# Four places for rounded weights and four buffers for landing pieces, in place of three and six

## The chip, the cores and the metric

The kernel runs on one core of one Trainium2 chip. The metric is the device time of one execution in microseconds (us), a median over runs.

## The reference

Each of 8 sequences x[n] of 512 rows and 2048 columns is multiplied with one of 16 weight matrices, chosen by an id, and the product is added to x. Each row of the sum is then scaled by one plus a gate: its mean over the first `length` columns goes through a convolution with 5 taps over the rows and a sigmoid.

```
w = weight[adapter_ids]                        # (8, 2048, 2048)
x = x + einsum('bsi,boi->bso', x, w)           # (8, 512, 2048)
y = einsum('bet,bt->be', x, mask) / length     # mean over the first `length` columns
gate = sigmoid(conv1d(y, conv_w, padding=2))   # over the rows e
out = x + x * gate[:, :, None]
```

## The kernel before

**Tiling.** The output columns of a batch are cut into 4 chunks of 512, and two chunks make a pair, so there are 16 pairs, n = 0 to 15; odd pairs end a batch. All matmuls are in float32r. To keep float32's accuracy each operand is split into a rounded part (hi) and a remainder (lo), and a product is hi*hi + lo*hi + hi*lo. Half of the contraction is computed plainly: 8 units C(c, u) of 24 matmuls each per pair. The other half is computed as a 2 by 2 block product by Strassen's scheme in Winograd's form, with 7 products instead of 8: 14 units P(r, v) of 12 matmuls each per pair. `ORDER` is the order of the 22 units of a pair; pair 0 and pair 15 have orders of their own.

**The way of a weight.** Weights and x come from memory in pieces of 512 KB. A piece lands in one of the `RAWS` buffers `raw[s % RAWS]`, where s is the piece's number in the list `pieces`. VectorE transposes it ("turns" it, `turn`, L434) into `wcl` (plain weights), `wblk` (blocks) or `xs` (x), and counts the semaphore `turned`. ScalarE rounds a unit into the ring: `round_w` (L810) writes `ring_hi[g % RING]`, where g is the unit's number. POOL (L1049) or VectorE (L516) makes the remainder `ring_lo[g % RING]`; units of products 1, 5 and 3 are VectorE's, the rest POOL's (in pair 0, products 5 and 6 are VectorE's). TensorE multiplies with the hi part (L1112, L1114; L1148, L1150) and then with the lo part (L1121; L1156) and counts `unit_used`.

**The two waits that the numbers set.** A unit is rounded when the unit `RING` before it has been used:

```
if g >= RING:
    act.wait_ge(unit_used, g - RING + 1)
```

A piece is loaded when the piece `RAWS` before it has been turned (L304; for the first 12 pieces ScalarE issues half of each, L790, behind the same wait):

```
if s >= RAWS:
    sp.wait_ge(turned, s - RAWS + 1)
```

**Order.** Every engine's order is written out by hand. SP's queue holds the loads of pieces in the order of `pieces`, and among them the loads of the residual into `x1` (`load_residual`, L320), 2 MB each. In pair 0 the first of these stands between pieces 21 and 22. ScalarE's order at the start mixes its halves of the first pieces with the casts of x (`round_plain_x`, L818) and of weights: the halves of pieces 4 and 5 stand ahead of the cast of C(0, 0), those of 6 and 7 ahead of the cast of x group 1, that of 8 ahead of C(0, 1), those of 9, 10 and 11 ahead of the casts of x groups 2 and 3. VectorE's order in pair 0 is: the head's turns with the remainders of x between them (L475), four block turns (pieces 8 to 11), four turns of x blocks (12 to 15) with steps of the convolution's band between them, the sums of x blocks (L493), eight block turns (16 to 23), and then the first addition out of PSUM (L555, `add_cl22`), for which TensorE waits before product 1. In an odd pair that is not the last, it turns four plain and two block pieces of the next batch's x in a row, two more a little later, then four block pieces of the next pair's weights (`turn_blocks`), makes one addition, and turns four plain pieces (`turn_plain`). In the even pair behind it come the means, two more sets of four turns with sums of x between them, the remainders of product 1 (`lo_w`) and the differences of weight blocks (`make_t`, L521).

Of the kernel before, what the change touches and what calls it, by code (L numbers as in the profile page):

```python
# [41 lines left out]
              ("C", 1, 1), ("C", 1, 2), ("P", 3, 0), ("P", 3, 1), ("C", 1, 3), ("P", 7, 0), ("P", 7, 1),  # L42
              ("P", 4, 0), ("P", 4, 1)]
UNITS = len(ORDER)
RING = 3

ON_DVE = [("P", r, v) for r in (1, 5, 3) for v in range(2)]

# [25 lines left out]
def lora_gate_program(nc, x, adapter_ids, lengths, weight, conv_w, out):  # L74
# [9 lines left out]
    N = B * PAIRS  # L84
    PAIR_COLS = 2 * ROWS
    ZS = 4
    RAWS = 6
    LOAD_INC = 16 * QUADS
    BAND_STEPS = 1 + 2 * (TAPS - 1)
    SETUP_STEPS = BAND_STEPS + 12 + 2 * (CHUNKS - 1)  # L90
# [36 lines left out]
    def unit(n, u):  # L127
        return UNITS * n + order(n).index(u)
# [41 lines left out]
    with ExitStack() as ctx:  # L170
        def sb(name, shape, dt=F32):
            return ctx.enter_context(nc.sbuf_tensor(name, shape, dt))

        def sem(name):
            return ctx.enter_context(nc.semaphore(name))
# [7 lines left out]
        xc_lo = sb("xc_lo", [P, 8, ROWS], F32R)  # L183
        ring_hi = sb("ring_hi", [P, RING, 2 * ROWS], F32R)
        ring_lo = sb("ring_lo", [P, RING, 2 * ROWS], F32R)
        wblk = sb("wblk", [P, 4, 4, ROWS])
        wcl = sb("wcl", [P, 8, ROWS])
        raw = [sb(f"raw{i}", [P, ZS, HALF]) for i in range(RAWS)]
        x1 = sb("x1", [P, ST, D])
# [25 lines left out]
        setup_steps = sem("setup_steps")  # L215
        raw_loaded = [sem(f"raw_loaded{i}") for i in range(RAWS)]
        turned = sem("turned")
# [53 lines left out]
        def unit_source(n, u):  # L271
            if n == 0 and u[:2] == ("C", 1):
                return wblk_half(2 + u[2] // 2, u[2] % 2)
            if u[0] == "C":
                return wcl[:, 2 * u[2]:2 * u[2] + 2, :].rearrange("p k o -> p (k o)")
            return wblk_half(SLOT_OF[u[1]], u[2])

        def raw_part(s, q, source):
            runs = source.shape[-1]
            return raw[s % RAWS][BLK * q:BLK * (q + 1)].rearrange("p c i -> p (c i)").rearrange("p (c i) -> p c i", i=runs)  # L280

# [14 lines left out]
        def _(sp):  # L296
            sp.dma_start(ids[:, :], adapter_ids.rearrange("(a n) -> a n", a=1)).then_inc(ids_loaded, 16)

            def load(name, source):
                s = PIECE[name]  # L300
                if s >= RAWS:
                    sp.wait_ge(turned, s - RAWS + 1)
                for q in range(QUADS // 2 if s < HEAD else QUADS):
                    sp.dma_start(raw_part(s, q, source), source[:, q].rearrange("n b c i -> (n b) c i")  # L304
                                 ).then_inc(raw_loaded[s % RAWS], 16)

# [81 lines left out]
        def _(dve):  # L388
# [124 lines left out]
            def lo_w(n, u):  # L513
                g = unit(n, u)
                dve.wait_ge(hi_ready, g + 1)
                nc.vector.tensor_tensor(ring_lo[:, g % RING, :], unit_source(n, u),  # L516
                                        ring_hi[:, g % RING, :].bitcast(F32), ALU.subtract).then_inc(lo_dve, 1)

# [265 lines left out]
        def _(act):  # L784
# [11 lines left out]
            def round_w(n, u):  # L796
                g = unit(n, u)
                if g >= RING:
                    act.wait_ge(unit_used, g - RING + 1)
                if n == 0 and u[:2] == ("C", 0):  # L800
# [486 lines left out]
```

## Time and profile before

| | |
|---|---|
| median of three runs | 1351.36 us (1351.2 to 1352.58) |
| profiled execution | 1352.55 us, its span 1350.8 us |
| TensorE busy | 1320.3 us, 98% of the span |
| VectorE busy | 1099.2 us, 81% |
| POOL busy | 873.2 us, 65% |
| ScalarE busy | 589.8 us, 44% |
| mean granted TensorE clock | 0.996 |
| moved by DMA | 236.15 MB, 175 GB/s over the span |

The span runs from the first to the last instruction. An engine's busy time is the union of its instructions; matmuls overlap one another, so that a busy share of 98% says that TensorE hardly ever stood still, not that it ran at its peak. Lines (L434) are those of the kernel below.

### The profile page before, as it was taken

The page shows a single profiled execution, that of the slowest core. Times are in us where ns is not written, and L with a number is a line of the kernel's source. Part 1 is how long each engine was busy: PE and PEld are TensorE (multiplying, and loading weights), DVE is VectorE, ACT ScalarE, POOL GpSimd, SP SyncE. Part 2 cuts the span into 40 slices and gives each one's busy share as a digit, 9 for nine tenths or more (in the row PEclk, how much of TensorE's full clock was granted, in tenths as well). Part 3 has the DMA queues.
Part 4 walks back from the last instruction along what each step waited for, and adds up shares of the span by engine and source line. Part 5 has one row for each costly group of instructions (what it writes and reads, how often), then busy time and mean ns, then how long its engine had stood idle before and what let it go on. Part 6 is the DMA issues. An engine that isn't in the chain of part 4 may idle for free.

```text
span 1350.8 us, 18328 instructions
## 1 busy us (share of the span) xinstructions
PE 1320.3 (98%) x5814; PEld 1087.1 (80%) x5814; DVE 1099.2 (81%) x898; ACT 589.8 (44%) x716; POOL 873.2 (65%) x572
## 2 busy tenths in 40 slices
PE   6989999999999999999999999999999999999996
PEld 5768887888888888888888888888888888888884
DVE  6897999769987599866998669985899759997554
ACT  3343454433554345532455334553345433454434
POOL 4964678637767377674686647776486754967453
PEclk9999999999999999999999999999999999999998
DMA  9939568865779567793777928679297793787303
GB/s 235 254 72 255 145 165 245 209 134 125 189 218 231 112 152 198 214 231 80 181 196 226 225 59 204 203 215 223 63 200 205 214 207 77 173 245 205 81 0 125
DMA packets 210403, 236.15 MB, mean 175 GB/s; under 512 B 30082, under 2 KB 193922, under 8 KB 210306
## 3 DMA queue, kind: packets, MB, share of 16 engines
q1 hardware_dynamic: 194850, 202.46, 63.3%
q10 hardware_dynamic: 15456, 32.52, 6.6%
q8 instruction: 46, 0.75, 0.3%
q14 instruction: 51, 0.42, 0.1%
HBM read 201.33 MB, written 33.55 MB: 174 GB/s over the span
## 4 chain that ended last, share of the span: by engine, by line
PE 82%; DVE 10%; issue 3%; DMA 2%; SPq 2%; ACTq 1%; ACT 0%; DVEq 0%
PE psum L1112 15%; PE psum L1114 14%; PE psum L1121 14%; PE psum L1148 13%; PE psum L1150 12%; PE psum L1156 12%; DMA raw<-weight 2%; SPq L304 2%; DVE x L555 2%; DVE wblk L521 1%; DVE ring_lo L516 1%; DVE xs L434 1%; DVE wblk L434 1%; DVE xs L493 1%; DVE wcl L434 1%
## 5 line engine op out<-in xcount | busy, mean ns | idle before, releaser
L1049 POOL TENSOR_TENSOR ring_lo<-wcl,ring_hi 128x512 fp32r<-128x512 f32 x248 | 356.8, 1464 | 371.6 <-ACT ring_hi L810 371.6
L1049 POOL TENSOR_TENSOR ring_lo<-wblk,ring_hi 128x512 fp32r<-128x512 f32 x268 | 440.7, 1672 | 86.9 <-ACT ring_hi L810 86.8
L1112 PE MATMUL psum<-ring_hi,xc_hi 128*128 128x512 f32 x1024 | 401.8, 392 | 12.5 <-ACT ring_hi L810 11.7
L810 ACT CAST ring_hi<-wblk 128x1024 fp32r<-128x1024 f32 x228 | 239.3, 1054 | 385.9 <-PE psum L1156 187.3
L1114 PE MATMUL psum<-ring_hi,xc_lo 128*128 128x512 f32 x1024 | 400.0, 391 | 0.0
L1148 PE MATMUL psum<-ring_hi,xs 128*128 128x512 f32 x888 | 347.0, 391 | 1.5 <-DVE x L555 1.5
L1150 PE MATMUL psum<-ring_hi,xs 128*128 128x512 f32 x888 | 345.8, 389 | 0.0
L1121 PE MATMUL psum<-ring_lo,xc_hi 128*128 128x512 f32 x1024 | 255.4, 389 | 0.0
L555 DVE TENSOR_TENSOR x<-psum,x 128x1024 f32<-128x1024 f32 x146 | 173.9, 1207 | 86.4 <-PE psum L1156 74.5
L810 ACT CAST ring_hi<-wcl 128x1024 fp32r<-128x1024 f32 x124 | 130.3, 1051 | 256.7 <-PE psum L1121 138.7
L1156 PE MATMUL psum<-ring_lo,xs 128*128 128x512 f32 x888 | 238.2, 390 | 3.6 <-POOL ring_lo L1049 3.0
L1112 PEld LDWEIGHTS psum<-ring_hi,xc_hi 128*128 128x128 f32 x1024 | 193.0, 189 | 55.2 <-ACT ring_hi L810 12.6
L1114 PEld LDWEIGHTS psum<-ring_hi,xc_lo 128*128 128x128 f32 x1024 | 193.2, 189 | 39.5
L1121 PEld LDWEIGHTS psum<-ring_lo,xc_hi 128*128 128x128 f32 x1024 | 192.3, 188 | 39.9
L521 DVE TENSOR_TENSOR wblk<-wblk 128x1024 f32<-128x1024 f32 x128 | 216.8, 1712 | 3.7
L1156 PEld LDWEIGHTS psum<-ring_lo,xs 128*128 128x128 f32 x888 | 166.2, 188 | 40.4 <-POOL ring_lo L1049 4.2
L1148 PEld LDWEIGHTS psum<-ring_hi,xs 128*128 128x128 f32 x888 | 166.7, 188 | 39.3 <-DVE x L555 2.6
L1150 PEld LDWEIGHTS psum<-ring_hi,xs 128*128 128x128 f32 x888 | 166.8, 188 | 34.1
L516 DVE TENSOR_TENSOR ring_lo<-wblk,ring_hi 128x1024 fp32r<-128x1024 f32 x94 | 122.1, 1311 | 79.0 <-ACT ring_hi L810 79.0
L434 DVE STREAM_TRANSPOSE wcl<-raw 128x1024 f32<-128x1024 f32 x124 | 143.8, 1210 | 31.1 <-POOL ring_lo L1049 24.1
L434 DVE STREAM_TRANSPOSE wblk<-raw 128x1024 f32<-128x1024 f32 x132 | 152.9, 1211 | 7.8 <-DMA raw<-weight 7.2
L869 ACT ACTIVATE junk<-x 128x512 bf16<-128x512 f32 x96 | 60.5, 630 | 48.2 <-DVE x L555 43.0
(57 smaller groups left out, 611.7 us busy)
## 6 DMA issues: line engine op xcount, KB each, us to landing
raw<-weight SPq DMA_DIRECT2D x1008, 128.0 KB, 4.1
x<-x SPq DMA_DIRECT2D x32, 1024.0 KB, 6.1
raw<-x SPq DMA_DIRECT2D x248, 128.0 KB, 4.2
out<-x ACTq DMA_DIRECT2D x28, 1024.0 KB, 5.9
out<-x SPq DMA_DIRECT2D x6, 512.0 KB, 3.6
raw<-weight ACTq DMA_DIRECT2D x16, 128.0 KB, 8.7
raw<-x ACTq DMA_DIRECT2D x8, 128.0 KB, 7.0
out<-x SPq DMA_DIRECT2D x2, 384.0 KB, 3.2
```

The lines of the kernel that those rows point to most:

```text
L434: nc.vector.transpose(to.rearrange("p t (c b) -> p t c b", b=BLK), raw[s % RAWS][:, :, :].rearrange("p c i -> p (c i)").rearrange("p (c t ...
L516: nc.vector.tensor_tensor(ring_lo[:, g % RING, :], unit_source(n, u), ring_hi[:, g % RING, :].bitcast(F32), ALU.subtract).then_inc(lo_dve, 1)
L521: nc.vector.tensor_tensor(wblk_half(to, v), wblk_half(a, v), wblk_half(c, v), ALU.subtract).then_inc(t_made, 1)
L555: nc.vector.tensor_tensor(part_of, psum[:, acc], part_of, ALU.add).then_inc(acc_read, 1)
L810: nc.scalar.copy(ring_hi[:, g % RING, :], unit_source(n, u)).then_inc(hi_ready, 1)
L1049: last = nc.gpsimd.tensor_tensor(ring_lo[:, g % RING, half], unit_source(n, u)[:, half], ring_hi[:, g % RING, half].bitcast(F32), ALU.subt ...
L1112: nc.tensor.matmul(acc, xc_hi[:, 2 * w + k, rows], hi, start=first(t) and k == 0, stop=False, skip_group_check=True)
L1114: nc.tensor.matmul(acc, xc_lo[:, 2 * w + k, rows], hi, start=False, stop=False, skip_group_check=True)
L1121: mm = nc.tensor.matmul(acc, xc_hi[:, 2 * w + k, rows], ring_lo[:, g % RING, k * ROWS:(k + 1) * ROWS], start=False, stop=last and k == 1, ...
L1148: nc.tensor.matmul(psum[:, acc, h, :], xs[:, hi, 2 * v + j, rows], w_hi, start=first and v == 0 and j == 0, stop=False, skip_group_check=True)
L1150: nc.tensor.matmul(psum[:, acc, h, :], xs[:, lo, 2 * v + j, rows], w_hi, start=False, stop=False, skip_group_check=True)
L1156: mm = nc.tensor.matmul(psum[:, acc, h, :], xs[:, hi, 2 * v + j, rows], ring_lo[:, g % RING, j * ROWS:(j + 1) * ROWS], start=False, stop=v ...
```

## The change

Two numbers change. `RING` sizes `ring_hi` and `ring_lo` (8 KB a place and partition together) and the wait of `round_w`. `RAWS` sizes the list of landing buffers (4 KB each) with their semaphores, and the waits of `load` and `load_head`. The memory taken stays the same. No instruction is added, removed or moved.

```
-RING = 3
+RING = 4
...
-    RAWS = 6
+    RAWS = 4
```

## Rows read from the trace of the kernel before

**Rows 1.** Busy time by stretch: stretch, length, busy us (x instructions) per engine, clock, DMA, GB/s.
```profile
60.00:80.00 20.00, 18.25 (x76) 13.60 (x76) 18.94 (x16) 8.13 (x9) 7.87 (x6) 1.00 0.75 156
80.00:100.00 20.00, 17.04 (x73) 13.18 (x72) 20.00 (x17) 7.94 (x11) 19.66 (x11) 1.00 0.17 43
281.60:363.20 81.60, 81.60 (x364) 67.70 (x364) 69.22 (x59) 31.39 (x38) 52.65 (x34) 1.00 0.59 134
```
**Rows 2.** Waits of TensorE, whole span: waited for; total us, times, longest.
```profile
PE psum L1156 <- POOL ring_lo L1049: 3.0, 2, 1.5
```
**Rows 3.** Timeline of ScalarE, pair 0: start us, us, instruction, [idle before <-releaser].
```profile
10.62 1.04 ACT L810 CAST ring_hi<-wcl 128x1024 fp32r<-128x1024 f32 x1 [2.89 <-DVE wcl L434]
...
16.08 4.78 ACTq L790 DMA_DIRECT2D raw<-weight  x6
20.90 2.00 ACT L818 CAST xc_hi<-xs 128x1024 fp32r<-128x1024 f32 x2 [3.92 <-issue]
...
78.26 2.00 ACT L810 CAST ring_hi<-wblk 128x1024 fp32r<-128x1024 f32 x2 [3.48 <-DVE wblk L521]
```
**Rows 4.** Timeline of the SP queue: pair 0, then pair 3.
```profile
22.03 9.54 SPq L304 DMA_DIRECT2D raw<-x  x16
...
44.74 0.95 SPq L320 DMA_DIRECT2D x<-x  x2
...
314.58 3.63 SPq L304 DMA_DIRECT2D raw<-x  x8
```
**Rows 5.** Timeline of VectorE, pair 0.
```profile
23.02 1.25 DVE L434 STREAM_TRANSPOSE wcl<-raw 128x1024 f32<-128x1024 f32 x1 [1.01 <-DMA raw<-weight]
24.18 2.32 DVE L475 TENSOR_TENSOR xc_lo<-xs,xc_hi 128x1024 fp32r<-128x1024 f32 x2
26.42 4.62 DVE L434 STREAM_TRANSPOSE wblk<-raw 128x1024 f32<-128x1024 f32 x4
30.96 1.20 DVE L434 STREAM_TRANSPOSE xs<-raw 128x1024 f32<-128x1024 f32 x1
...
42.76 7.93 DVE L493 TENSOR_TENSOR xs<-xs 128x1024 f32<-128x1024 f32 x4
50.61 6.86 DVE L434 STREAM_TRANSPOSE wblk<-raw 128x1024 f32<-128x1024 f32 x6
...
62.18 1.25 DVE L434 STREAM_TRANSPOSE wblk<-raw 128x1024 f32<-128x1024 f32 x1 [1.02 <-DMA raw<-weight]
```
**Rows 6.** Busy time by stretch while the residual loads.
```profile
53.00:54.00 1.00, 1.00 (x6) 0.81 (x5) 1.00 (x1) 0.00 (x0) 1.00 (x2) 1.00 1.08 430
```
**Rows 7.** Timeline of TensorE: product 1 in pairs 0 and 4.
```profile
64.59 0.51 PE L1148 MATMUL psum<-ring_hi,xs 128*128 128x512 f32 x1 [0.74 <-DVE x L555]
...
381.16 0.39 PE L1148 MATMUL psum<-ring_hi,xs 128*128 128x512 f32 x1
```
**Rows 8.** Timeline of VectorE: pair 1, then pair 3 into pair 4.
```profile
128.93 1.25 DVE L434 STREAM_TRANSPOSE wcl<-raw 128x1024 f32<-128x1024 f32 x1 [0.92 <-DMA raw<-weight]
...
307.23 1.23 DVE L555 TENSOR_TENSOR x<-psum,x 128x1024 f32<-128x1024 f32 x1 [1.94 <-PE psum L1156]
...
313.32 6.86 DVE L434 STREAM_TRANSPOSE xs<-raw 128x1024 f32<-128x1024 f32 x6
...
335.92 4.61 DVE L434 STREAM_TRANSPOSE wblk<-raw 128x1024 f32<-128x1024 f32 x4
...
341.56 4.60 DVE L434 STREAM_TRANSPOSE wcl<-raw 128x1024 f32<-128x1024 f32 x4
...
381.26 1.21 DVE L516 TENSOR_TENSOR ring_lo<-wblk,ring_hi 128x1024 fp32r<-128x1024 f32 x1
```
**Rows 9.** Loads of pieces, 310 to 330 us (by line), 335 to 350 us (one line).
```profile
raw<-x SPq DMA_DIRECT2D x8, 128.0 KB, 3.2
...
L304 SPq DMA_DIRECT2D raw<-weight x25: 316/317/319, 337.3 to 349.6; - x25
...
DMA to landing us min/median/max: 2.6/3.7/4.7
```

## The prediction

> **What bounds the kernel now.** The stretches of the span come first [rows 1]: a whole pair from 281.6 us on keeps TensorE busy for all of its 81.60 us, while between 60 and 100 us it lacks 1.75 and 2.96 us. So the kernel is bound by TensorE, and what the change can give back lies in the first pair: of those 4.7 us, 3.0 are waits for POOL's remainders [rows 2]. Second comes the question how near another engine is to setting the pace. VectorE is it. In an odd pair it waits 1.94 us for TensorE at 307.23 us and from there works with hardly a pause through the turns of x and of the next pair's weights [rows 8]. The remainder for the second half of product 1 of the next pair (pair 4) starts at 381.26 and ends at 382.47 us [rows 8]; TensorE begins that unit at 381.16 us [rows 7], does eight matmuls at 0.227 us (81.60 us over 360), and wants the remainder at 382.97. The slack is 0.5 us after 75 us of VectorE's work. What stops VectorE in this stretch stops TensorE.
>
> **The fourth place of the ring.** It removes one wait: ScalarE's rounding of a unit waits for the unit four back, not three. It adds no instruction. Of TensorE's waits after the first matmul only those 3.0 us for POOL come through the ring, at product 7 of pair 0 [rows 2]. POOL's run there starts with product 3, and ScalarE rounds (P, 6, 1) and (P, 3, 0) together at 78.26 us, after 3.48 us of waiting for VectorE's difference [rows 3], not for a place. A fourth place doesn't move that start. I take 0; the bounds are 0 and -4.7 us (all idle time of 60 to 100 us), and +3 us, these waits once more, if POOL's earlier work slows VectorE's.
>
> **Four landing pieces: the start.** Piece s now waits for the turn of piece s-4, not s-6. Pieces 0 to 11 are issued half by SP, half by ScalarE, and on ScalarE each wait holds what stands behind it: casts. Piece 11 stands ahead of the casts of x groups 2 and 3 and now waits for piece 7, turned from 23.02 to 24.27 us [rows 5]. Its two issues take 0.80 us each (4.78 over 6, [rows 3]), so the casts start at 25.9, not 20.90 us [rows 3], and take 1.0 each; VectorE's two remainders (2.32 us for two, [rows 5]) end at 29.1, and the block turns start there, not at 26.42. The first ends at 30.3, which lets piece 12 go: four issues at 0.60 us (9.54 over 16, [rows 4]), the last at 32.1, landed 3.2 us later [rows 9] at 35.3. It was turned from 30.96 us on [rows 5]: 4.3 us lost. The three behind it have 2 to 4 us of band steps between them and follow. ScalarE's issue of piece 5 (wait for piece 1) also delays the first cast of weights, at 10.62 us [rows 3], by some 1 us, and the second by more; TensorE gets 2 to 3 us late, which the next step covers.
>
> Then eight pieces in a row, 16 to 23. Before, six lay ready at 50.61 us, and the last was turned at 62.18 + 1.25 = 63.43 us [rows 5]. While VectorE made its sums (42.76 to 50.61, [rows 5]) the queue went on loading: pieces 20 and 21, then 2 MB of residual, issued at 44.74 us [rows 4]. Now four lie ready and the queue stands until piece 16 is turned: 50.61 + 4.3 + 1.2 = 56.1 us. The four issues of piece 20 (0.317 us each, [rows 9]) end their wait at 57.1; it lands 3.7 us after the last [rows 9], 60.8; piece 21 comes 2.17 us later (where turns wait for loads, 0.92 of waiting and 1.25 of turn, [rows 8]), 63.0; the residual, 2.1 MB at 430 GB/s [rows 6], takes 4.9 us, 67.9; pieces 22 and 23 land at 70.1 and 72.2 and the turn ends at 73.5. That is **10.1 us** late. TensorE has nothing to cover it: product 1 already waited 0.74 us at 64.59 [rows 7] for the very addition that follows this turn. Bounds: 6 us (the cast chain costs nothing), 13 us (landing at 4.7 us, the longest of rows 9, at each of three steps).
>
> **Four landing pieces: the handovers.** In the seven odd pairs with a successor VectorE has two bursts longer than four. First, six pieces of x from 313.32 us, 6.86 us long [rows 8]. The fifth now waits for the first's turn; today SP's eight issues at that point begin at 314.58 and take 3.63 us, 0.454 each [rows 4]. Fifth: last issue 315.94, landed at 319.1; VectorE is ready for it at 313.32 + 4 x 1.143 = 317.9. Sixth: 2.17 later, 321.3, turned at 322.4, not 320.18: 2.2 us lost. Second, four block pieces from 335.92, one addition, four plain pieces from 341.56 to 346.16 [rows 8]. The fifth's last issue is three issues after 337.3 (SP's first issue there, just behind the first turn, [rows 9]), 338.25; landed 341.95, then 344.1, 346.3, 348.5 at 2.17 us a piece; the last turn ends at 349.7: 3.5 us lost. Together 5.7 us, less the slack of 0.5: **5.2 us** of TensorE per handover. After each, VectorE waits for TensorE again (the 1.94 us of rows 8 recur), so the next handover starts afresh: 7 x 5.2 = 36.4 us. The other bursts of four are over 5 us apart and cost nothing by the same working.
>
> Bounds of a handover: landing at 2.6 us, the shortest of rows 9, and pieces at SP's pace of 4 x 0.317 = 1.27 us leave 1.3 us at the x burst and nothing at the other, 0.8 after the slack; landing at 4.7 us gives 3.7 + 4.5 - 0.5 = 7.7 us. I take 5.2, since the period of 2.17 us comes from turns that waited for just such pieces. The seven give 6 to 54 us.
>
> One rule speaks against that sum. Rows 9 show 3.2 and 3.7 us from issue to landing for 128 KB. The Trainium skill, "DMA: Bandwidth & Descriptors", section "Anatomy of one DMA", fits about 2.0 us plus the bytes over 436 GB/s, for the software path; that is 2.3 us by its figures, an estimate from that page. By it a handover would lose under 1 us and the kernel end near 1364; by the rows it loses 5.2. These loads go by hardware queues, and the rows are this kernel's own, so I hold to them.
>
> **Sum.** 10.1 + 36.4 = 46.5 us on the profiled execution's 1352.55 us (span 1350.8 and 1.75 around it) is 1399; on the median of the three runs, 1351.36 (the profiled one lies 1.2 above it), 1397.9. I say 1398.
>
> **Rivals.**
> *Only the start pays.* The handovers are covered: TensorE's clock, gate and ring leave VectorE room there, or the landings are at the short end. For it: the bound of 0.8 us, and the idle time that VectorE has elsewhere in a pair. Against: hardly a pause between 307 and 382 us. 10 + 7 x 0.8 gives 1367, with nothing at the handovers 1361; I put it at 1364. The Trainium skill's fit of a transfer, above, would end here too.
> *The place pays and the pieces don't matter* (the other side). Place: product 7 of pair 0. If a place, not the difference, holds ScalarE's rounding at 78.26 us, POOL starts a unit sooner, and the 4.7 us go: 1346.7. It decides if, besides, fewer than 4.7 us of loads become visible, that is if pieces 20 to 23 land before VectorE asks, for which the queue would have to land four pieces and 2 MB in about 7 us. Rows 6 against it.
> *Nothing visible.* Gain and loss within 0.2%: the start at its lower bound, 6 us, against 4.7 us: 1352.
> *More than the sum.* At each stall POOL and VectorE fall further behind each other, or landing takes 4.7 us: 13 + 54 us, 1418.
>
> **How the numbers follow.** Both losses as worked out: 0.61 (its own range 1376 to 1412). Only the start: 0.20. More: 0.09. Faster: 0.05. Nothing: 0.05. A change under 0.2% (2.7 us) can't be told from none here. Slower is 0.61 + 0.20 + 0.09 = 0.90, same 0.05, faster 0.05. The range runs from the case of the start alone to near the upper bounds: 1362 to 1415, which leaves out the last three cases.
>
> **What would show it.** Right: TensorE's wait at product 1 of pair 0 grows from 0.74 to some 8 us behind VectorE's addition; VectorE's turns of plain weights get waits for loads of about 1 us apiece in every odd pair; TensorE's busy time in the two-pair cycle falls under its span by about 5 us, once per two pairs. Wrong: the waits for loads appear but TensorE's do not (slack that I missed), or the later pairs have no waits for loads (landings at the short end), or TensorE's 3.0 us for POOL are gone and nothing else grew.

## The result, and the profile after

The changed kernel took 1447.0 us (median of four runs, 1436.4 to 1448.5) against 1351.7 us for the kernel before on the same chip: a ratio of 1.069, 95% interval 1.067 to 1.071. It is slower, as forecast, but by 95 us and not by 46: the time lies outside the range. In a later set of five runs it took 1440.5 us (1439.3 to 1444.5), a ratio of 1.065. The profiled execution took 1446.19 us with a span of 1444.4 us, 93.6 us more than the one of before.

The stretches come first again. Columns as in [rows 1].

```profile
60.00:80.00 20.00, 7.88 (x32) 6.13 (x31) 7.05 (x7) 4.54 (x6) 9.17 (x8) 0.72 1.00 251
281.60:363.20 81.60, 81.60 (x361) 67.46 (x360) 56.05 (x45) 30.36 (x40) 48.70 (x35) 1.00 0.63 149
```

Between 60 and 80 us TensorE lacks 12.1 us, not 1.75. The long stretch is still full: by now the work is some 30 us late, so that the next handover reaches TensorE behind its end. VectorE worked for 56 us in it, not 69.

Next, what TensorE waited for in the whole changed kernel (total us, times, longest). [Rows 2] answers to the last line.

```profile
PE psum L1112 <- DVE x L555: 34.0, 8, 6.2
PE psum L1156 <- DVE ring_lo L516: 20.1, 7, 4.2
...
PE psum L1148 <- DVE x L555: 12.1, 1, 12.1
...
PE psum L1156 <- POOL ring_lo L1049: 2.2, 2, 1.4
```

The waits for POOL fell by 0.8 us. The 0.74 us at product 1 of pair 0 [rows 7] became 12.1 us, and two waits for VectorE, 0.2 and 0.5 us in the kernel before, grew: 34.0 us for its additions, 33.3 of them ahead of the first unit of an even pair, and 20.1 us for its remainders, 16.5 of them at product 1. (13.6 us for ScalarE lie at the start: 11.95 and 1.66 us, against 11.7 before.)

Why VectorE is late in pair 0, in its timeline [rows 5]:

```profile
46.56 6.82 DVE L493 TENSOR_TENSOR xs<-xs 128x1024 f32<-128x1024 f32 x4
53.31 4.61 DVE L434 STREAM_TRANSPOSE wblk<-raw 128x1024 f32<-128x1024 f32 x4
59.01 1.25 DVE L434 STREAM_TRANSPOSE wblk<-raw 128x1024 f32<-128x1024 f32 x1 [1.09 <-DMA raw<-weight]
61.77 1.25 DVE L434 STREAM_TRANSPOSE wblk<-raw 128x1024 f32<-128x1024 f32 x1 [1.51 <-DMA raw<-weight]
73.43 1.25 DVE L434 STREAM_TRANSPOSE wblk<-raw 128x1024 f32<-128x1024 f32 x1 [10.42 <-DMA raw<-weight]
75.69 1.25 DVE L434 STREAM_TRANSPOSE wblk<-raw 128x1024 f32<-128x1024 f32 x1 [1.01 <-DMA raw<-weight]
```

and on the SP queue, where in [rows 4] both residual loads had gone out at 44.74 us:

```profile
38.10 20.40 SPq L304 DMA_DIRECT2D raw<-weight  x24
58.55 0.95 SPq L320 DMA_DIRECT2D x<-x  x2
```

Four turns, then four waits. The third, for piece 22, is the longest that VectorE has for a load: in the queue this piece stands behind 2 MB of residual, which went out 13.8 us later than before.

A handover (pair 3 into pair 4), where [rows 8] had six turns of x and four of plain weights without a pause:

```profile
343.93 4.60 DVE L434 STREAM_TRANSPOSE xs<-raw 128x1024 f32<-128x1024 f32 x4
349.61 1.25 DVE L434 STREAM_TRANSPOSE xs<-raw 128x1024 f32<-128x1024 f32 x1 [1.07 <-DMA raw<-x]
352.05 1.25 DVE L434 STREAM_TRANSPOSE xs<-raw 128x1024 f32<-128x1024 f32 x1 [1.20 <-DMA raw<-x]
...
354.33 3.44 DVE L516 TENSOR_TENSOR ring_lo<-wblk,ring_hi 128x1024 fp32r<-128x1024 f32 x2
...
376.02 1.25 DVE L434 STREAM_TRANSPOSE wcl<-raw 128x1024 f32<-128x1024 f32 x1 [0.17 <-DMA raw<-weight]
378.92 1.25 DVE L434 STREAM_TRANSPOSE wcl<-raw 128x1024 f32<-128x1024 f32 x1 [1.65 <-DMA raw<-weight]
381.18 1.25 DVE L434 STREAM_TRANSPOSE wcl<-raw 128x1024 f32<-128x1024 f32 x1 [1.01 <-DMA raw<-weight]
383.44 1.25 DVE L434 STREAM_TRANSPOSE wcl<-raw 128x1024 f32<-128x1024 f32 x1 [1.02 <-DMA raw<-weight]
384.61 2.32 DVE L555 TENSOR_TENSOR x<-psum,x 128x1024 f32<-128x1024 f32 x2
```

2.27 us at x and 3.85 us at the plain weights, and then TensorE, which waited for the second of the two additions from 384.61 us on (it ends at 386.93):

```profile
387.08 0.76 PE L1112 MATMUL psum<-ring_hi,xc_hi 128*128 128x512 f32 x1 [5.43 <-DVE x L555]
```

Where the time went along the span is read by setting the start of each TensorE unit against the start of the same unit in the kernel before. Product 1 of pair 0 began at 78.10 us, not 64.59: 13.5 us late. At the first unit of a pair, how late it is:

| unit | changed kernel | with small stores (below) |
|---|---|---|
| pair 0, product 7 | 12.5 | 12.9 |
| pair 2 | 24.3 | 26.1 |
| pair 4 | 36.5 | 32.9 |
| pair 6 | 46.0 | 39.2 |
| pair 8 | 60.3 | 48.1 |
| pair 10 | 69.2 | 56.1 |
| pair 12 | 79.7 | 64.0 |
| pair 14 | 88.1 | 72.3 |
| last product of pair 15 | 93.5 | 74.1 |

So 12.5 us are the start. Then pair 1 adds 9.4 us (21.9 at its unit C(1, 2), which began at 163.58 us before and at 185.49 after); in the six profiles with four places it adds 7.2 to 9.5. Then the seven handovers with what follows them give 72.5 us, 10.4 each where 5.2 were forecast; the last 0.9 us come back.

### The profile page after: what moved, and what is told of

Its sections match the earlier page's. It is cut to its first block and busy times, and to the rows that moved or that the text cites. A ratio compares the mean times of both kernels' runs of the same rounds, so it can differ in the third digit from the quotient of the medians.

```text
span 1444.4 us, 18327 instructions
## 1 busy us (share of the span) xinstructions
PE 1350.0 (93%) x5814; PEld 1106.6 (77%) x5814; DVE 1097.1 (76%) x898; ACT 584.6 (40%) x716; POOL 862.4 (60%) x572
## 3 DMA queue, kind: packets, MB, share of 16 engines
q1 hardware_dynamic: 194850, 202.46, 56.1%
## 5 line engine op out<-in xcount | busy, mean ns | idle before, releaser
L1049 POOL TENSOR_TENSOR ring_lo<-wcl,ring_hi 128x512 fp32r<-128x512 f32 x248 | 374.6, 1538 | 460.0 <-ACT ring_hi L810 460.0
L1049 POOL TENSOR_TENSOR ring_lo<-wblk,ring_hi 128x512 fp32r<-128x512 f32 x268 | 419.1, 1593 | 97.9 <-ACT ring_hi L810 96.8
L1112 PE MATMUL psum<-ring_hi,xc_hi 128*128 128x512 f32 x1024 | 409.4, 400 | 47.6 <-DVE x L555 34.0
L1114 PE MATMUL psum<-ring_hi,xc_lo 128*128 128x512 f32 x1024 | 406.9, 397 | 0.0
L1148 PE MATMUL psum<-ring_hi,xs 128*128 128x512 f32 x888 | 351.9, 396 | 12.3 <-DVE x L555 12.1
L1150 PE MATMUL psum<-ring_hi,xs 128*128 128x512 f32 x888 | 350.9, 395 | 0.0
L1112 PEld LDWEIGHTS psum<-ring_hi,xc_hi 128*128 128x128 f32 x1024 | 197.8, 193 | 93.0 <-issue 36.0
L1156 PE MATMUL psum<-ring_lo,xs 128*128 128x512 f32 x888 | 244.7, 398 | 22.3 <-DVE ring_lo L516 20.1
L434 DVE STREAM_TRANSPOSE wcl<-raw 128x1024 f32<-128x1024 f32 x124 | 150.3, 1232 | 92.9 <-DMA raw<-weight 92.6
L521 DVE TENSOR_TENSOR wblk<-wblk 128x1024 f32<-128x1024 f32 x128 | 208.1, 1645 | 3.7
L1148 PEld LDWEIGHTS psum<-ring_hi,xs 128*128 128x128 f32 x888 | 169.9, 191 | 51.3 <-DVE x L555 14.7
L1150 PEld LDWEIGHTS psum<-ring_hi,xs 128*128 128x128 f32 x888 | 169.9, 191 | 35.8
```

The source lines that it names most:

```text
L434: nc.vector.transpose(to.rearrange("p t (c b) -> p t c b", b=BLK), raw[s % RAWS][:, :, :].rearrange("p c i -> p (c i)").rearrange("p (c t ...
L521: nc.vector.tensor_tensor(wblk_half(to, v), wblk_half(a, v), wblk_half(c, v), ALU.subtract).then_inc(t_made, 1)
L1049: last = nc.gpsimd.tensor_tensor(ring_lo[:, g % RING, half], unit_source(n, u)[:, half], ring_hi[:, g % RING, half].bitcast(F32), ALU.subt ...
L1112: nc.tensor.matmul(acc, xc_hi[:, 2 * w + k, rows], hi, start=first(t) and k == 0, stop=False, skip_group_check=True)
L1114: nc.tensor.matmul(acc, xc_lo[:, 2 * w + k, rows], hi, start=False, stop=False, skip_group_check=True)
L1148: nc.tensor.matmul(psum[:, acc, h, :], xs[:, hi, 2 * v + j, rows], w_hi, start=first and v == 0 and j == 0, stop=False, skip_group_check=True)
```

## Experiments

**Which of the two edits?** Three places, as before, with four landing pieces; and with five.

```diff
-RING = 4
+RING = 3
-    RAWS = 4
+    RAWS = 4          # 5 in the second kernel
```

> Three places, four landing pieces: the change without its first half. If the whole loss is that of the landing pieces and the fourth place of the ring does nothing, the time is that of the changed kernel, 1447 us, within 5 us. If the fourth place gave something back, it is longer by that much, up to 4.7 us for the first pair or some us for each of seven handovers (1452 to 1480). If the fourth place does harm, by putting POOL's work beside VectorE's, it is shorter, 1400 to 1440.

> Three places, five landing pieces. By the working of the prediction (one piece lands per 2.2 us, 3 to 4 us after its last issue) a burst of six or eight turns then lacks some 1 us at its end, which the 2.1 us of slack at the first plain unit of the next pair hide; the start loses some 6 to 9 us because the residual still comes ahead of the last pieces. So 1357 to 1365. If the loss goes with the number of pieces in flight as such, half of it stays: about 1400.

Measured: 1433.4 us with four pieces (1428.0 to 1440.7; ratio 1.061, 1.057 to 1.065) and 1375.6 us with five (1373.7 to 1376.7; ratio 1.017, 1.016 to 1.019). Four landing pieces alone carry some 82 of the 95 us. The fourth place gives nothing back. The fifth buffer is worth more than the sixth: with five, 24 us are lost, with four, 82. With five VectorE's turns of plain weights wait for loads for 20.0 us, 22 times; in the changed kernel, 92.6 us and 71 times. The forecast for five was too low by 11 to 19 us.

**Start or handovers?** Six landing buffers in both, but a piece waits for the turn of the fourth one back either in pieces 0 to 39 or from piece 40 on (three places).

```diff
+    def depth(s):
+        return 4 if s < 40 else RAWS       # the second kernel: RAWS if s < 40 else 4
-                if s >= RAWS:
-                    sp.wait_ge(turned, s - RAWS + 1)
+                if s >= depth(s):
+                    sp.wait_ge(turned, s - depth(s) + 1)
```

(the same on ScalarE's queue)

> Six buffers and three places as before, but pieces 0 to 39 (the start and pair 1) wait as with four; from piece 40 on as with six. If start and handovers add up, the loss is what TensorE has lost in the changed kernel by the middle of pair 1: 18 us, so 1369. The prediction's own term for the start would give 1361. If the later pairs have slack for a late start, under 1360.

> The other half: pieces 0 to 39 wait as with six, all later ones as with four. If start and handovers add up, 1447 less 18 us: 1429, some 11 us for each of seven handovers. By the prediction's term for the handovers (5.2 us each), 1388. If a late start is what makes the handovers dear, under 1380.

Measured: 1367.0 us (1364.3 to 1370.2; ratio 1.011) and 1420.0 us (1417.0 to 1421.5; ratio 1.050). 15.8 and 68.7 us are 84.5 us together, against 82.2 us with four pieces throughout: the parts add up, and the later part is the larger.

**What stands at the wait for piece 22?** The changed kernel, with the first residual load behind piece 23.

```diff
-                        if n == 0 and z == 2:
-                            load_residual(b, 0)
...
+                if n == 0:
+                    load_residual(b, 0)
```

> The changed kernel with the first residual load issued behind pieces 22 and 23, not ahead of them. If the 10.4 us wait for piece 22 in pair 0 is that load ahead of it in the queue, the wait falls to about 1 us; the addition behind then waits for the residual instead, whose first half lands some 7 us after its issue at 63 us, so that some 5 to 7 us are won: 1440. If the wait is landing time that any piece has there, no change: 1447.

Measured: 1433.1 us (1429.8 to 1437.4; ratio 1.061), 7 us under the 1440 expected, by as much as the two sets of runs of the changed kernel differ. In VectorE's timeline of this kernel piece 22 came 1.59 us late, and the addition waited for the residual itself:

```profile
64.02 1.25 DVE L434 STREAM_TRANSPOSE wblk<-raw 128x1024 f32<-128x1024 f32 x1 [1.59 <-DMA raw<-weight]
...
69.00 1.23 DVE L555 TENSOR_TENSOR x<-psum,x 128x1024 f32<-128x1024 f32 x1 [1.13 <-DMA x<-x]
```

Product 1 of pair 0 is 5.7 us late, not 13.5. So most of the 10.42 us is the residual in the queue. The forecast priced it at the 430 GB/s of [rows 6], the rate of one microsecond. From issue to landing its two halves of 1 MB took 8.3 and 12.3 us in the changed kernel, and 9.3 and 12.6 us already in the kernel before.

While they landed in the changed kernel, all loads together moved what the last column shows:

```profile
62.00:65.00 3.00, 3.00 (x15) 2.50 (x14) 1.02 (x1) 1.80 (x2) 3.00 (x3) 1.00 0.98 347
65.00:68.00 3.00, 0.98 (x5) 0.47 (x3) 0.00 (x0) 0.00 (x0) 3.00 (x3) 1.00 1.07 302
68.00:71.00 3.00, 0.00 (x0) 0.00 (x0) 0.00 (x0) 0.00 (x0) 1.45 (x2) 0.64 1.11 219
```

347, 302, 219 GB/s, and this is shared: the loads of 128 KB behind the residual (a quarter of a piece each) go beside it.

The same move in the kernel before, and the load in two halves there, as versions that might beat both (`load_residual` gets a third argument, the halves to load):

```diff
-                            load_residual(b, 0)            # ahead of piece 22
+                            load_residual(b, 0, (1,))      # the half that the first addition needs; none in the first kernel
...
+                if n == 0:
+                    load_residual(b, 0, (0,))              # behind piece 23; all of it in the first kernel
```

> The kernel before (three places, six pieces) with the first residual load behind piece 23. There pieces 22 and 23 were waited for by 2.4 and 1.0 us. If the queue is the bound of the start, product 1 of pair 0 starts 0.7 us sooner, VectorE's work behind it up to 3.4 us sooner, and part of TensorE's waits of pair 0 goes: 1347 to 1350. If the addition then waits for the residual, no change or up to 3 us more.

> The kernel before (three places, six landing pieces), with the first residual load in two: its half h=1 (1 MB), which the first addition needs, ahead of piece 22 as it is, the other half behind piece 23. Theory: in the kernel before, TensorE's 0.74 us at product 1 and the addition ahead of it hang on the last turns of pair 0, which wait for nothing, so the first addition and the time don't move: 1351 to 1352.5 us. Rival: pieces 22 and 23 land some 2.4 us sooner and the turns that follow the burst with them, which gives 1 to 3 us: 1348.5 to 1350.5 us.

Measured: 1352.1 us, ratio 1.0003 (0.9994 to 1.0012), and 1350.0 us, ratio 0.9994 (0.9984 to 1.0004). Neither is told apart from no change, though 1350.0 lies in the range of the rival. In the first the addition waits 3.34 us for the residual in place of the turns, and ends as late as before.

**Stores in the way?** In pairs 2, 6, 10 and 14 of the changed kernel a turn of the second plain set waits 4.2 to 5.3 us, where the forecast had no cost. In pair 6, on VectorE:

```profile
592.21 1.25 DVE L434 STREAM_TRANSPOSE wcl<-raw 128x1024 f32<-128x1024 f32 x1 [4.97 <-DMA raw<-weight]
```

and the DMA issues between 575 and 595 us (KB each, median us to landing):

```profile
raw<-weight SPq DMA_DIRECT2D x19, 128.0 KB, 6.2
out<-x ACTq DMA_DIRECT2D x2, 1024.0 KB, 8.2
x<-x SPq DMA_DIRECT2D x2, 1024.0 KB, 9.3
```

The loads of 128 KB land in 6.2 us (median) in this window, beside stores and residual, not in 3.7 [rows 9]. The pieces that VectorE waits for here stand ahead of the residual in SP's queue, so SP's own wait for a finished store (L320) isn't what holds them. The test takes the stores nearly away: of the batches 0 to 6 only 64 of 1024 columns are stored, and the rest of the output isn't written.

```diff
-                act.dma_start(out_v[bass.ds(b, 1), p, h].rearrange("n p t j -> (n p) t j"),
-                              x1[:, 2 * h:2 * h + 2, p * PAIR_COLS:(p + 1) * PAIR_COLS]).then_inc(stored[p][h], 16)
+                act.dma_start(out_v[bass.ds(b, 1), p, h].rearrange("n p t j -> (n p) t j")[:, :, 0:64],
+                              x1[:, 2 * h:2 * h + 2, p * PAIR_COLS:p * PAIR_COLS + 64]).then_inc(stored[p][h], 16)
```

> The changed kernel with 64 of the 1024 columns in each store of batches 0 to 6 (the rest of those outputs is not written). If the stores, which run beside the four plain pieces of each even pair, are what delays the last of these, the waits of 4 to 5 us for it go, product 1 of pairs 2, 6, 10 and 14 is no longer late against the pair's start, and the time falls by some 20 us to 1427. If the delay comes from four buffers alone (issue, landing, 2.2 us a piece), it stays: 1445.

> Three places and four landing pieces, with stores of 64 of 1024 columns for the batches 0 to 6 (the rest of the output is not written). The same kernel with four places and small stores took 1427.06 us (1426.21 to 1428.78). Theory: the fourth place harms only at the start, where the first unit of product 1 of pair 0 came 3.9 us later with four places (delta 13.51 against 9.64 us), so this kernel takes 1421 to 1424 us. Rival: the whole difference between the two kernels with full stores (1447 and 1433.4) belongs to the place, then 1413 to 1415 us. Second rival: the place does nothing at all and the difference is the chance of which stores collide, then 1426 to 1428 us.

Measured: 1427.1 us with four places (1426.2 to 1428.8; ratio 1.056, 1.054 to 1.058) and 1424.1 us with three (1422.2 to 1426.0; ratio 1.054, 1.053 to 1.056). The waits of 4 to 5 us are gone. The last two of the plain pieces of pair 6 (eight loads of 128 KB), with full stores and then with small ones:

```profile
DMA to landing us min/median/max: 5.0/6.3/8.9
DMA to landing us min/median/max: 3.5/3.8/4.2
```

The residual loads are there in both, so it is the stores that matter. The runs scatter less too: 2.6 and 3.8 us between lowest and highest, against 12 and 5 us in the two sets of the changed kernel. The stores cost the changed kernel 20 us by the first set of its runs and 13 by the second (1440.5). In the kernel before they cost nothing that shows: with six buffers VectorE waits for no load after 130 us. Three places gave 1424.1 us, between the theory (1421 to 1424) and the rival by which the place does nothing (1426 to 1428); the intervals of the two kernels overlap.

**A low clock, or VectorE?** After a wait such as that at 387.08 us TensorE runs at half its clock. The granted clock by stretch of the changed kernel:

```profile
384.00:388.00 4.00, 0.92 (x2) 0.83 (x3) 3.86 (x6) 3.22 (x4) 2.10 (x2) 0.78 1.13 233
388.00:392.00 4.00, 4.00 (x11) 3.06 (x10) 4.00 (x4) 0.66 (x1) 4.00 (x3) 0.50 0.75 154
```

0.50 is 1.2 GHz of 2.4. The first unit takes 8.3 us, not 5.4. The test fills the wait with six float32 matmuls, some 5 us, whose result nothing uses; first with full stores, then with small ones.

```diff
+                    if w == 0 and p == 0:
+                        for _ in range(6):
+                            nc.tensor.matmul(psum[:, GAMMA, 0, :], band[:, 0, :], column[:, :], start=True, stop=True,
+                                             skip_group_check=True)
```

> The changed kernel with six extra matmuls of 512 columns in float32 (some 5 us, into a part of PSUM that is started afresh behind them) on TensorE at the head of every even pair, where it stands idle for 5 to 6 us; they add nothing to the output. If half of what follows the wait is the lower clock, the first plain unit of an even pair takes 5.44 us again instead of 7 to 8, and the time falls by 7 times about 2.2: 1432. If the long first unit is late data, nothing falls, and it may rise by the extra matmuls: 1447 to 1455.

> The changed kernel with small stores (64 of 1024 columns for the batches 0 to 6, the rest of the output not written), and six float32 matmuls of 512 columns, some 5 us, at the head of each pair that follows an odd one, in the time in which TensorE waits for the addition. With small stores alone it took 1427.06 us; there TensorE's first unit of these pairs took about 7 us, not 5.44, at a granted clock of 0.82 to 0.84, and its second unit came 1.6, 1.6, 2.1, 2.9, 2.2, 3.0 and 2.2 us later than the first (15.6 us in all), with nothing waiting after that in most pairs. Theory: without the stores in the way the half clock after the wait is a cost of its own, which the collision hid in the kernel with full stores; then this kernel takes 1412 to 1418 us. Rival: VectorE's chain to the remainder of product 1 sets the pace in any case; the clock stays at 1.00, the wait reappears at product 1, and the time is 1425 to 1430 us.

Measured: 1455.1 us with full stores (1448.5 to 1459.7; ratio 1.075) and 1424.0 us with small ones (1420.5 to 1425.2; ratio 1.053, 1.051 to 1.055). The clock stays at 1.00 at the handover; into pair 4, with small stores:

```profile
372.00:400.00 28.00, 28.00 (x118) 21.24 (x117) 23.92 (x25) 12.80 (x18) 15.86 (x11) 1.00 0.69 154
```

The wait for the addition is filled. It comes back one step later. TensorE's waits with small stores alone:

```profile
PE psum L1112 <- DVE x L555: 37.0, 7, 6.5
...
PE psum L1156 <- DVE ring_lo L516: 6.4, 3, 3.0
```

and with the filled wait:

```profile
PE psum L1156 <- DVE ring_lo L516: 15.2, 9, 3.4
...
PE psum L1112 <- DVE x L555: 1.7, 3, 0.8
```

With small stores alone the second units of these pairs are late by 15.6 us more than the first ones, added over the seven pairs. With the wait filled, some 3 us of time came back (1427.1 to 1424.0, on two chips), less than the 9 to 15 of the theory. VectorE's chain up to the remainder of product 1 sets the pace; the clock costs some 0.4 us a handover on top. With full stores the time rose: every run lies above those of the changed kernel, and at each of the seven handovers the second half of product 1 is late by 4.2 to 5.9 us more than the first. Why it rose is open.

**Does the fourth place cost 3 or 13 us?** Both kernels with four pieces again, on one chip, five rounds.

> The changed kernel again, beside the one with three places and four landing pieces on the same chip. Theory: with full stores both scatter by several us, since small differences decide in which pairs a load meets a store (small stores scattered by 3 us, full ones by 12), and the place itself costs the 3 us that the two kernels with small stores differ by; then this one's median lies between 1436 and 1449 us and its runs overlap with the other's. Rival: the place costs 13 us with full stores; then 1446 to 1449 us, and no run of it under the other's highest.

> Three places and four landing pieces again, beside the changed kernel. Theory: median between 1428 and 1445 us, with runs that overlap those of the changed kernel. Rival: 1431 to 1435 us, every run under those of the changed kernel.

Measured: 1440.5 us with four places (1439.3 to 1444.5) and 1437.8 us with three (1435.6 to 1443.5). The runs overlap and the medians are 2.7 us apart, as with small stores (2.9 us). In both pairs of kernels the 95% intervals overlap (here 1.064 to 1.067 against 1.062 to 1.065), so a cost of some 3 us is likely but not shown. The 13 us of the first pair of runs were mostly scatter: waits of over 4 us in the second plain set fall in pairs 2, 6, 10 and 14 of the first profile of the changed kernel, and in pairs 2, 4, 10 and 14 of the second. At the start the two kernels differ in POOL's order. With four places POOL makes eight remainders in a row, beside VectorE's band steps:

```profile
33.79 11.04 POOL L1049 TENSOR_TENSOR ring_lo<-wblk,ring_hi 128x512 fp32r<-128x512 f32 x8 [0.83 <-ACT ring_hi L810]
```

where with three places four come in that run, and the rest later (here from the second set of runs):

```profile
33.51 5.49 POOL L1049 TENSOR_TENSOR ring_lo<-wblk,ring_hi 128x512 fp32r<-128x512 f32 x4 [0.84 <-ACT ring_hi L810]
41.29 2.87 POOL L1049 TENSOR_TENSOR ring_lo<-wblk,ring_hi 128x512 fp32r<-128x512 f32 x2 [2.30 <-ACT ring_hi L810]
```

With four places product 1 of pair 0 was 13.1 to 14.5 us late in five profiles. With three places it was 9.5 and 9.6 us late in two profiles, but 13.0 in that with small stores and 12.5 in that which waits as with four only up to piece 39; in these two VectorE's sums took 7.93 us, not 5.87. So three places can start as late as four, and the start alone doesn't make the 3 us. That POOL's work slows VectorE there fits these rows, but was not tested by itself.

## Why the prediction was wrong

**What bounds the kernel.** Right: TensorE sets the time, and VectorE's stretch from the odd pair into the next has next to no slack. The bound of a handover was the chain that the prediction named, up to the remainder of product 1; that shows once the wait ahead of it is filled (in six of the seven handovers TensorE then waits 1.3 to 1.5 us for the remainder of the first half, one step ahead of the one named). In the changed kernel itself most of the loss appears earlier, at the addition ahead of the first unit, a place that the prediction did not look at.

**The fourth place.** Taken at 0, bounds -4.7 and +3. The medians put its cost at about 3 us, at the end of the bounds where "POOL's earlier work slows VectorE's", but not clear of noise; a gain is nowhere seen. One reading was off: the 3.0 us of waits for POOL lie at the second half of product 3 (89.53 us) and the first half of product 7 (94.03), not both at product 7. 2.2 us of them remained.

**The start, 10.1 us.** 12.5 measured at product 7, 13.5 at product 1. The steps up to the burst were right in kind, and somewhat too dear: the block turns began at 27.95 us (29.1 forecast), piece 12 was turned at 33.61 (35.3), the burst began at 53.31 (54.9), 2.7 us late and not 4.3. After that the residual was mis-sized: this step failed. From the turn of piece 21 to that of piece 22 the forecast had 4.9 us for 2.1 MB at 430 GB/s and 2.2 for the piece, 7.1; it was 11.7 us (61.77 to 73.43). That is 4.6 us more, and with piece 21 turned 1.2 us sooner than forecast, 10.1 becomes 13.5. The experiment with the residual behind shows it: the loss falls to 5.7 us. The price could be read from the trace of the kernel before, where the second half landed 12.6 us after its issue.

**The handovers, 5.2 us each.** The two terms that were worked out are right: 2.3 us measured at x against 2.2, and 3.85 us at the plain weights against 3.5. The fit of the Trainium skill's "DMA: Bandwidth & Descriptors", section "Anatomy of one DMA", would have made a handover cost under 1 us; the trace holds with the rows, not with it. But 10.4 us were lost per handover, for three reasons. (The lower bound was too low: it took 0.317 us from issue to issue, which is what one takes; the 25 issues of [rows 9] start 0.51 us apart, 2 us a piece. With the shortest landing that gives, as an estimate, 1.3 us at x and 2.6 at the plain weights, so 3.4 us a handover and not 0.8.)

*The price of VectorE's other work.* With small stores and the filled wait, the chain from VectorE's last wait for TensorE to the end of the remainder takes 82.96 us (mean of six odd pairs, 81.4 to 84.1); in the kernel before it takes 75.24 (307.23 to 382.47, [rows 8]). That is 7.7 us more, and the waits for loads in it are 6.1. Of the other 1.6 us, 0.7 are in the turns: one that has waited takes its full 1.25 us, where turns in a row come every 1.14 (4.60 us for four, their ends overlapping). The rest is the sum of VectorE's instructions with two inputs that became longer or shorter. In five of the six pairs two remainders in a row grew by 1.1 us. The changed kernel shows how: they took 3.44 us at 354.33, where the two in the kernel before took 2.33. POOL began a remainder of its own at 355.19, in the middle of them:

```profile
355.19 7.24 POOL L1049 TENSOR_TENSOR ring_lo<-wblk,ring_hi 128x512 fp32r<-128x512 f32 x4 [1.94 <-ACT ring_hi L810]
```

In the kernel before POOL's began at 324.68 us, after VectorE's two had ended at 323.55. The Trainium skill, "SBUF — State Buffer", section "SBUF: two separate sides", says that a VectorE instruction with two inputs in SBUF and a POOL instruction that reads SBUF hold the same ports one at a time, for a whole instruction; the trace agrees, with 1.1 us for one such meeting: the second remainder runs from 355.45 to 357.77 us, while POOL's instruction ends at 356.69. With the slack of 0.5 us taken off, 7.2 us are left of a handover, and 0.4 more for the low clock.

*"The other bursts of four are over 5 us apart and cost nothing by the same working."* This sentence failed, and it is the largest miss. It failed at the second plain set of the even pairs, where loads that the six buffers had taken in early now run beside the stores: 13 to 20 us in all, 1.9 to 2.9 a handover. And it failed in pair 1 ahead of its handover, where two bursts of four stand one addition apart (93.91 and 99.56 us in the kernel before), not over 5 us. There the second burst of four block turns, which the kernel before did in one row of 4.60 us at 99.56 us, waits four times in the changed one:

```profile
113.58 1.25 DVE L434 STREAM_TRANSPOSE wblk<-raw 128x1024 f32<-128x1024 f32 x1 [1.49 <-DMA raw<-weight]
115.33 1.25 DVE L434 STREAM_TRANSPOSE wblk<-raw 128x1024 f32<-128x1024 f32 x1 [0.50 <-DMA raw<-weight]
117.52 1.25 DVE L434 STREAM_TRANSPOSE wblk<-raw 128x1024 f32<-128x1024 f32 x1 [0.95 <-DMA raw<-weight]
119.82 1.25 DVE L434 STREAM_TRANSPOSE wblk<-raw 128x1024 f32<-128x1024 f32 x1 [1.05 <-DMA raw<-weight]
...
145.51 1.25 DVE L434 STREAM_TRANSPOSE wcl<-raw 128x1024 f32<-128x1024 f32 x1 [1.02 <-DMA raw<-weight]
```

Those four are 4.0 us. The second residual load follows them on the SP queue (at 116.42 us, 99.15 before), and behind it eight pieces for which VectorE already waited one by one in the kernel before. So nothing takes up the delay: the last of the eight is turned 16.6 us later than in [rows 8], and the second half of product 1 of pair 1 goes from 12.5 to 16.6 us late. The rest of the 9.4 us of pair 1 comes at products 1 and 3, behind waits for VectorE's remainders; the x burst (3.9 us of waits) and the half clock fit it, but were not tested by themselves.

**The sum as measured.** 12.5 for the start, 9.4 for pair 1, seven times 7.6 us (7.2 and 0.4) for the handovers, 13 to 20 for the stores, less 0.9: 87 to 94 us, against 88 to 95 in the two sets of runs. The term for the stores is itself the difference of two kernels; the others alone make 74 us, against 75 measured with small stores. Of the forecast's 46.5 us, the start lacks 2.4 us and the handovers 2.4 us each, and pair 1 and the stores are not in it at all.

**The rivals.** "Only the start", "the place pays" and "nothing visible" are out. "More than the sum" named one of the right mechanisms, POOL and VectorE in each other's way, but stopped at 1418 us, since it had neither the stores nor pair 1.

## What to carry to other kernels

A buffer that lies ready is worth what it hides at its worst moment, not on the average: go through every burst that the buffers feed, in every pair that differs from the rest, and ask what else will use the DMA queues when its loads come later, stores and large loads above all. Price a late load that stands behind a large one by how long the large one took to land beside others, not by the best rate of a microsecond. When a tight engine is shifted by a few us, allow for its meeting other engines' instructions that it used to miss.

## What the runs showed of the hardware

While 2 MB of residual landed, with loads of 128 KB issued behind it, all loads together went from 347 down to 219 GB/s; one microsecond in the kernel before had shown 430. The second half of the residual took 12.3 to 12.6 us to land. Loads of 128 KB took 5.0 to 8.9 us to land beside stores of 1 MB, and 3.5 to 4.2 us beside stores of 64 KB. A VectorE remainder took 2.32 us, not 1.2, where a POOL remainder began before it. And a wait of 5.4 us on TensorE was followed by a granted clock of 0.50 from 388 to 392 us; with small stores the first units behind such waits looked like a cost of 15.6 us in the whole kernel, but only some 3 us came back when the clock was kept up.
